# Vision-transformer tower: value weights loaded from the scalar engine's DMA queue

### Which function is being tuned?

```python
q = jnp.einsum('bnf,nfd->bnd', flat, Wq) + bq
k = jnp.einsum('bnf,nfd->bnd', flat, Wk) + bk
v = jnp.einsum('bnf,nfd->bnd', flat, Wv) + bv
scores = jnp.einsum('bnd,cnd->nbc', q, k) / jnp.sqrt(jnp.float32(ATT))
attn = jnp.einsum('nbc,cnd->bnd', jax.nn.softmax(scores, axis=-1), v)
...
att = ln + flat @ p1_w + p1_b
h = att @ w0 + b0
...
h = h @ w4 + b4
proj = h + att @ p2_w + p2_b
return jax.nn.softmax(proj, axis=2)
...
def step(h, inp):
    a, b, c = inp
    h = a * h + b
    y = h * c[:, None, :]
    return (h, y)
```

### Which lines change?

The two value transfers of a pair leave SyncE's program. ScalarE issues them: for pairs 0, 1 and 2 behind the copies of the first, second and third fold product (the third also behind `weff_ps`), for pair n + 3 behind its copy of the values of pair n. SyncE's loop loses its extra turn and the wait for `v_done` ahead of the values; its wait for `v_done` ahead of the patches stays. Bytes, shapes, slots and TensorE's order are as before.

```diff
-            for n in range(NPAIR + 1):
-                if n < NPAIR and n % 2 == 0:
+            for n in range(NPAIR):
+                if n % 2 == 0:
...
-                if n < NPAIR:
-                    if n >= RING:
-                        sp.wait_ge(kq_done, n - RING + 1)
-                    for i in range(2):
-                        at = ((n % RING) * 3 + i) * PIECE
-                        sp.dma_start(ring[:, at:at + PIECE], a["wkq"][n, i]).then_inc(kq_loaded[n % RING][i], 16)
-                if n:
-                    if n > RING:
-                        sp.wait_ge(v_done, n - RING)
-                    at = ((n - 1) % RING * 3 + 2) * PIECE
-                    for i in range(2):
-                        sp.dma_start(ring[:, at + i * PIECE // 2:at + (i + 1) * PIECE // 2],
-                                     a["wv"][n - 1, i]).then_inc(v_loaded[(n - 1) % RING][i], 16)
-                if n < NPAIR and n == GROUP_OF[n].p0:
+                if n >= RING:
+                    sp.wait_ge(kq_done, n - RING + 1)
+                for i in range(2):
+                    at = ((n % RING) * 3 + i) * PIECE
+                    sp.dma_start(ring[:, at:at + PIECE], a["wkq"][n, i]).then_inc(kq_loaded[n % RING][i], 16)
+                if n == GROUP_OF[n].p0:
...
+            def load_v(n):
+
+                at = (n % RING * 3 + 2) * PIECE
+                for i in range(2):
+                    act.dma_start(ring[:, at + i * PIECE // 2:at + (i + 1) * PIECE // 2],
+                                  a["wv"][n, i]).then_inc(v_loaded[n % RING][i], 16)
+
             def fold_all():
...
                     for i in range(KT):
                         fn(m[:, i, :], ps_w[i % 2][:, 0:D],
                            ACT.Copy).wait_op(fold_ps, f * KT + i + 1, "sem-ge").then_inc(fold_copied, 1)
+                    if f == RING - 1:
+                        act.wait_ge(weff_ps, 1)
+                    if f < RING:
+                        load_v(f)
...
                 fn(v_sb[:, n - g.p0, 0:D], ps_v[:, 0:D], ACT.Copy).wait_op(v_done, n + 1, "sem-ge").then_inc(v_copied, 1)
+                if n + RING < NPAIR:
+                    act.wait_ge(v_done, n + 1)
+                    load_v(n + RING)
```

### What does the profiler show before the change?

How to read it: one execution, slowest core, us unless ns; L and a number is a source line. 1 busy time by engine, 2 the same in 40 slices (tenths; PEclk the granted TensorE clock), 3 DMA queues, 4 the chain that set the end, 5 groups by cost and what they waited for, 6 DMA issues and landing times.

```text
span 480.2 us, 10852 instructions; the slowest of 8 cores (473.2 to 480.2 us)
## 1 busy us (share of the span) xinstructions
PE 419.2 (87%) x4506; PEld 261.9 (55%) x4506; DVE 144.9 (30%) x387; ACT 104.1 (22%) x348; POOL 32.2 (7%) x88
## 2 busy tenths in 40 slices
PE   0699999989996979999968999999697999996483
PEld 0699974545543445765533557655253576654472
DVE  3000010112320124932001259321022593112395
ACT  1011111113310115501100154011011640111450
POOL 0000000010010020100000201100002011000101
PEclk9988899998999989999997899999898999998568
DMA  7999879999999999999999999999999999960000
GB/s 206 270 310 335 300 240 313 335 337 334 336 341 326 336 337 342 333 336 336 330 325 345 338 324 335 344 337 326 337 335 330 346 325 339 335 227 2 1 0 10
DMA packets 25030, 139.22 MB, mean 290 GB/s; under 512 B 2883, under 2 KB 5718, under 8 KB 16406
## 3 DMA queue, kind: packets, MB, share of 16 engines
q1 hardware_dynamic: 24390, 138.13, 86.9%
q10 hardware_dynamic: 592, 0.40, 0.3%
HBM read 138.12 MB, written 0.40 MB: 288 GB/s over the span
## 4 chain that ended last, share of the span: by engine, by line
PE 59%; DMA 25%; SPq 5%; DVE 4%; ACT 3%; issue 2%; POOL 0%; POOLq 0%; ACTq 0%; DVEq 0%
DMA ring<-in_wkq 23%; PE ps_kq L380 22%; PE ps_w L380 15%; PE ps_v L380 8%; PE ps_o L380 7%; PE ps_mix L380 3%; DMA bffn_bc<-in_bffn 3%; PE ps_att L380 2%; SPq L368 2%; ACT d_stack L727 2%; PE ps_att L476 2%; DVE work L929 1%; SPq L351 1%; DVE work L921 1%; SPq L339 1%
## 5 line engine op out<-in xcount | busy, mean ns | idle before, releaser
L380 PE MATMUL ps_kq<-ring,xring 128*8 128x96 f32 (+1 forms) x2304 | 158.6, 293 | 22.8 <-DMA ring<-in_wkq 22.7
L380 PEld LDWEIGHTS ps_kq<-ring,xring 128*8 128x8 f32 (+1 forms) x2304 | 63.5, 105 | 111.7 <-issue 109.4
L380 PE MATMUL ps_v<-ring,xring 128*64 128x192 f32 x768 | 84.3, 342 | 0.0
L833 DVE TENSOR_TENSOR kT_sb<-ps_att,p 96x256 f32<-96x256 f32 x32 | 13.4, 420 | 170.4 <-PE ps_att L476 170.4
L380 PEld LDWEIGHTS ps_v<-ring,xring 128*64 128x64 f32 x768 | 47.5, 138 | 20.5 <-issue 13.1
L380 PE MATMUL ps_o<-wout,work 128*128 128x192 f32 (+1 forms) x240 | 44.5, 351 | 2.1 <-DVE work L929 2.1
L737 ACT ACTIVATE work<-ps_w,neglam 128x128 f32<-128x128 f32 (+1 forms) x120 | 32.4, 348 | 34.9 <-DVE work L913 34.8
L380 PEld LDWEIGHTS ps_o<-wout,work 128*128 128x128 f32 (+1 forms) x240 | 34.0, 180 | 5.6 <-DVE work L929 3.5
L921 DVE TENSOR_TENSOR_SCAN work<-work 128x544 f32<-128x544 f32 (+3 forms) x35 | 33.1, 947 | 0.0
L380 PE MATMUL ps_w<-ring 128*128 128x192 f32 x72 | 15.8, 392 | 15.0 <-DMA ring<-in_w3t 11.1
L929 DVE TENSOR_TENSOR work<-work,bc_rep 128x512 f32<-128x512 f32 (+3 forms) x35 | 28.0, 800 | 0.3
(11 more groups left out here) (127 smaller groups left out, 321.9 us busy)
## 6 DMA issues: line engine op xcount, KB each, us to landing
ring<-in_wkq SPq DMA_DIRECT2D x64, 1152.0 KB, 27.4
ring<-in_wv SPq DMA_DIRECT2D x64, 576.0 KB, 27.0
xring<-in_x SPq DMA_DIRECT2D x16, 768.0 KB, 27.5
ring<-in_w3t SPq DMA_DIRECT2D x2, 1152.0 KB, 12.1
work<-in_w2t SPq DMA_DIRECT2D x1, 2304.0 KB, 19.0
wout<-in_w1t SPq DMA_DIRECT2D x1, 2304.0 KB, 25.2
wout<-in_wout SPq DMA_DIRECT2D x1, 2304.0 KB, 11.2
ring<-in_w SPq DMA_DIRECT2D x1, 576.0 KB, 4.7
```

What stands on the lines that cost most here:

```text
L380: return nc.tensor.matmul(o, l, r, start=start, stop=stop, skip_group_check=True)
L833: v.tensor_tensor(kT_sb[:, :, :, :].rearrange("p h e c -> p (h e) c"), ps_att[0:DH, 0:256].rearrange("p (i c) -> p i c", c=NB), bk[:, n, : ...
```

### How fast was the old version?

| what | value |
|---|---|
| time, median of 3 runs | 480.12 us (479.6 to 483.71) |
| span of the profiled execution, slowest core | 480.2 us (cores 473.2 to 480.2) |
| TensorE busy | 419.2 us (87%) |
| VectorE / ScalarE / GpSimd busy | 144.9 / 104.1 / 32.2 us |
| DMA read from HBM | 138.12 MB, 288 GB/s over the span |
| share of the chain that ended last: PE / DMA | 59% / 25% |

### What did the forecast say?

The prediction took loads to bound the kernel from 72 to about 425 us. Overtaking 8 us less a 3.5 us gain, ScalarE's issuing 0, gave net +4.5 us and 484.5 us, range 475 to 491.

### Did it help?

Change in run time: +1.2%.

The changed kernel took 485.36 us (median of 4 runs, 484.06 to 486.19), the kernel before 479.86 us beside it. The ratio is 1.0122, 95% interval 1.0079 to 1.0164: slower by 5.5 us in the medians.

A forecast was written before the change was run, and what follows sets the result against it.

The forecast's parts named there:

- whatever moves the landing of the last awaited weights moves the end: Last TensorE wait for key/query weights ends near 366 us; then TensorE is busy 70.2 of 71 us, so that landing sets the end.
- the values would land early: In their own queue values skip 27 us of other loads and land up to 2.3 pairs further ahead than before.
- the two queues take turns: Assumed for SyncE's and ScalarE's queues sharing the DMA engines, shown by no row; values then land soon after their slot is free.
- The size of the overtaking: Key/query weights that TensorE waits for give way to values by 2.3 pairs x 3.5 us = 8 us.
- the delay is paid once, early, and kept to the end: Net +4.5 us, paid at TensorE's early waits for key/query weights and kept to the end.
- The gain: Values of pair 1, requested near 46 us instead of 66, fill 3.5 of 4.3 us of unused DMA in the fold: about 3.5 us.
- ScalarE's issuing cost: ScalarE issues two transfers per pair between its other work, mostly hidden: nothing to 2 us, taken as 0.
- The rival, that the queues share by age: Order of use survives across both queues and only the fold's gap is filled: 476.6 us; no chance of its own given.

### Why the prediction held in its time, and which steps missed

**The main cause is the order of landing.** The kernel works through 32 pairs of patches, for each the keys and queries and, one pair later, the values. With a queue of their own, the value weights landed ahead of the key/query weights that TensorE stood waiting for. The last key/query weights of pair 26 were asked for at 336.9 us before and 336.4 us after the change, and landed at 364.7 and 370.3 us (means of the eight cores), 5.6 us later. ScalarE's copy of the keys and queries came 8.1 us behind in both kernels, and from there to the end they took 103.7 and 104.3 us. So nearly all of the 5.5 us that the kernel lost (485.36 against 479.86 us, ratio 1.0122) is there, and the step that whatever moves the landing of the last awaited weights moves the end held. By that copy 123.6 MB had moved in the changed kernel and 121.8 MB before; at 334 GB/s that is 5.4 us. The values of pair 26 landed at 373.1 us, ahead of that copy (378.3 us), where before they landed at 378.6 us, behind it (372.9 us).

**The rate was no cause.** Between 75 and 410 us the change moved 111.8 MB per core, a kernel that kept one queue and only asked for the values of pair 1 as early as the change does moved 111.7, and took 0.9979 of the time before. The kernel before moved 112.2; the 0.4 MB are 1.3 us, which the change had gained by 75 us (22.5 MB moved by then, for 22.05).

**Nor was the granted clock, though it fell.** From 75 to 370 us it was 0.87 to 0.93 on the cores of the change, 0.91 to 0.96 before. But two cores of the kernel before, at 0.91 and 0.92, came to the copy of pair 26 at 369.2 and 372.9 us, and three cores of the change, at 0.91, at 377.1 to 378.9 us. On every core of the change the last wait for key/query weights ahead of that copy ended between 369.0 and 371.6 us, before between 360.9 and 366.1 us. These waits did not grow in total (19.5 us for 20.7 from 75 to 372 us, means of the cores): slower matmuls used the time up. So the loss shows in when the weights land, not in how long TensorE waits.

**The forecast that the values would land early held.** A value transfer took 15.3 us to land after the change and 27.0 before (medians on the slowest core). The condition set for it, that the two queues take turns, held too: between 226 and 268 us, while both had work on core 0, SyncE's queue moved 1302 packets and ScalarE's 1318. The Trainium skill, "DMA: Bandwidth & Descriptors", section "Queues, rings and completion order", says that a DMA engine takes turns between the queues that have work; the packet counts and the landing times agree with that.

**The size of the overtaking came out near the forecast, if anything below it.** The forecast had the values 2.3 pairs further ahead and 8 us for it. Against that kernel with one queue and the values of pair 1 early, the second queue cost 6.9 us (1.0122 / 0.9979 = 1.0143, of 480), which the intervals of the two ratios hardly tell from 8; and 2.0 MB more had moved at pair 26 (123.6 against 121.6), which is 1.7 pairs of 1.18 MB and 6.0 us at 334 GB/s.

**That the delay is paid once, early, and kept to the end did not hold.** The copy of the keys and queries came 9.1 us later than before at pair 5, 2.1 us at pair 16, 5.7 at pair 20, 2.5 at pair 24 and 5.4 at pair 26 (means of the cores). The delay was lost and partly won back in each group of pairs, and the time shows what it was at the last wait. At pair 5 only 5.0 of the 9.1 us were the landing of the weights; the rest TensorE lost behind it, on core 0 at a granted clock of 0.50 for 13 us.

**The gain was the term that missed most.** The forecast put 3.5 us on filling a gap in the loads between 40 and 72 us, while the kernel multiplies its five linear layers into one matrix (the fold). With one queue and only the values of pair 1 asked for early, the kernel took 0.9979 of the time before (0.9951 to 1.0006), 1.0 us less; and the change with those values late again took 1.0132 for 1.0122. The 4.3 us of unused DMA were read from the slowest core alone. On core 0 of the same execution the same time lacks 1.2 us, on cores 4 to 7 0.4 us or less. The gap lay where the fold was slow: the granted clock from 40 to 60 us was 0.85 or 0.86 on cores 0 to 3 and 0.93 to 1.00 on the others. With the early request and one queue no core had a gap left in the profile, and its slowest core still took 480.5 us. The two misses point the opposite way (gain 2.5 us too large, loss 1.1 us too large), so that 4.5 us forecast and 5.5 measured lie so close is in part luck.

**ScalarE's issuing cost was put at nothing, and the runs bear that out as far as they go.** Its 64 value transfers took 0.42 us each at the median, 1.2 at most, and TensorE's two largest groups of waits for ScalarE came to 4.6 and 4.1 us on the slowest core, 5.6 and 4.0 before. With the values requested two pairs back, from the same engine and as often, the copy of the keys and queries of pair 6 came 6.5 us earlier than in the change and the whole kernel lost 0.64% instead of 1.22%. TensorE then waited 8.7 to 12.4 us per core for values, which is likely why it did not regain more.

**The rival, that the queues share by age, is out.** It would have kept the order and given 476.6 us. On core 0 the first values of pair 26, asked for some 12 us behind the last key/query weights of that pair, landed 1.2 us ahead of them.

**That values which pass cost time was shown; that half of them cost half, and that a second queue is free, was not.** With half of each pair's values on the second queue the loss was 0.90% (0.42 to 1.38), with all of them 1.22% (0.79 to 1.64). The excess was 1.1 MB at pair 26, for 1.8, but at pairs 16 and 24 it was the larger of the two (2.3 and 2.1 MB, for 1.0 and 0.9). Two kernels that put second halves of everything on the second queue lost 1.42% and 1.44%. In them the two halves of pair 26's key/query weights landed together, or the second ahead of the first, and TensorE was done with them 10.6 and 11.7 us behind the last, for 8.1 with one queue, where the first piece lands 3.5 us ahead. For the first of the two some 3 us of its loss have no account. With every load split by rows over both queues the excess was only 0.4 MB, but its time was spoiled by a lower rate, 283 GB/s on core 0.

### What carries over to other kernels?

Where loads fill the DMA engines, as here, a second queue adds no bandwidth (333.7 GB/s between 75 and 410 us, 335.0 before); it lets some bytes pass others, so a stream in the order of use belongs on one queue, and what waits last (here the key/query weights) must not be passed by what is already early. To tell order from rate, count the bytes moved up to the moment when a given piece of work is done: the same bytes later is rate, more bytes is order. First check that the engine does that work equally soon behind the landing (8.1 us in both kernels at pair 26, 4.5 and 8.9 us at pair 5 of core 0), as a late engine lets bytes run ahead too. Read a gap in the loads on all cores before pricing it, not on the slowest one.

### What did the runs show of the hardware?

Two queues with work took turns packet by packet, not byte by byte. The change on core 0, 226 to 268 us (q1 SyncE's, q10 ScalarE's; packets, MB):

```profile
q1 hardware_dynamic: 1302, 9.03, 63.5%
q10 hardware_dynamic: 1318, 4.91, 36.3%
```

The packets of the value queue were smaller (3.7 KB in the mean, for 6.9), so with as many turns it got a third of the bytes. On cores 1 and 4 the counts were 1131 with 1153 and 1147 with 1145 packets, from 226 to 262 us.

Loads cut into two transfers of 64 partitions each, one on either queue, moved at 283 GB/s between 75 and 410 us on core 0, with the DMA share at 1.02, where the change moved 329 and 334 in its two profiles. The Trainium skill, "DMA: Bandwidth & Descriptors", section "Rules for kernel authors", advises one transfer of 128 partitions over two to disjoint halves; the run agrees, and the price here was 14% of the rate (283 of 329).

A lower granted clock can hide in waits. In the change's profile core 6 had a granted clock of 0.87 from 75 to 370 us and waited 9.8 us in all for key/query weights, core 4 had 0.93 and waited 26.0 us; they copied the keys and queries of pair 26 at 379.8 and 377.0 us. The waits differ by 16.2 us, the copies by 2.8.
